# Expert tiles of 128 rows in 142 slots in place of 256-row tiles in 156 slots

## What was changed

Tiles have 128 rows. A slot still works on 256 rows and has two tiles, and there are 142 slots. For each bin the table first lists its full pairs of tiles, up to 96 slots in all; in these, both tiles have the same two experts and the matmuls of layer 1 stay 256 columns wide. The 128-row tiles left over fill the remaining 46 slots two at a time, each tile with its own pair of experts, and layer 1 there runs 128 columns wide. The rounds are 23 of 6 slots and one of 4. The weights are one tensor, and TensorE computes the addresses of a group of matmuls in a run of register additions ahead of it. It reads one packed table entry a slot instead of one every three slots. SyncE loads a slot's rows with two transfers of 128 rows. Pads are shorter (128 rows a bin), all are issued by SyncE, two behind the loads of each slot in rounds 1 to 3, and are waited for ahead of round 16's loads; the table is computed for 12 columns of 57 bins in place of 8 columns of 29.

```diff
-TILE = 256
-HALVES = TILE // P
+TILE = P
+HALVES = 2
 REGION = TOKENS + 2 * TILE
 EMPTY_ROW = NP // 2 * REGION
 ROWS = EMPTY_ROW + TILE
-SLOTS = TOKENS // TILE + NP
+SLOTS = (TOKENS // TILE + NP) // HALVES
 UNROLL = 6
 OUT_SLOTS = 3
 OUT_BUFS = 4
-ROUNDS = SLOTS // UNROLL
-GROUP = 3
-WINDOW = GROUP + 1
-GROUPS = UNROLL // GROUP
-COLS = GROUPS * WINDOW
-ENTRY = GROUPS + UNROLL
-assert SLOTS % UNROLL == 0 and UNROLL % OUT_SLOTS == 0 and ROUNDS <= P and ROWS < 2 ** 24
-assert P * (E * E) ** WINDOW <= 2 ** 31 and (E * E) ** WINDOW <= 2 ** 24
+ROUNDS = -(-SLOTS // UNROLL)
+TAIL = SLOTS - (ROUNDS - 1) * UNROLL
+PAIRED = 16
+PAD_ROUNDS = 3
+PADS_PER_SLOT = 2
+BINS = 2 * NP
+COLS = HALVES * UNROLL
+ENTRY = UNROLL + COLS
+assert TOKENS // TILE + NP == SLOTS * HALVES and 0 < TAIL < UNROLL and ROUNDS <= P and ROWS < 2 ** 24
...
-        "slot": UNROLL * p[:, None] + (GROUP * np.arange(GROUPS)[:, None] + np.arange(-1, GROUP)[None, :]).reshape(1, COLS),
-        "bin": row(np.arange(NP + 1)),
-        "tile0": row(np.append(np.where(sign > 0, first, first - (TILE - 1)), EMPTY_ROW)),
-        "tilestep": row(np.append(sign * TILE, 0)),
-        "experts": row([a * E + b for a, b in PAIRS] + [1]),
-        "packing": row(P * (E * E) ** (np.arange(COLS) % WINDOW)),
+        "slot": COLS * p[:, None] + np.arange(COLS)[None, :],
+        "bin": row(np.arange(BINS + 1)),
+        "tile0": row(np.tile(np.where(sign > 0, first, first - (TILE - 1)), 2)),
+        "tilestep": row(np.append(np.tile(sign * TILE, 2), 0)),
+        "experts": row([a * E + b for a, b in PAIRS] * 2 + [1]),
+        "packing": row((E * E) ** (np.arange(COLS) % HALVES)),
...
-        def write_pads(engine, bins, written):
+        def write_pads(engine, bins):
 
             for n in bins:
                 start = engine.value_load(pad_rows[0:1, n:n + 1], min_val=0, max_val=ROWS - TILE)
-                engine.dma_start(rows_dram[bass.ds(start, TILE), :].rearrange("(a p) c -> p a c", p=P),
-                                 pad_tile[:].unsqueeze(1).broadcast_to([P, HALVES, ROW])).then_inc(written, 16)
+                engine.dma_start(rows_dram[bass.ds(start, TILE), :], pad_tile[:]).then_inc(pads_written, 16)
...
             sp.wait_ge(count_steps, PAD_STEPS)
-            write_pads(sp, range(0, NP, 3)[:PADS_BEFORE], pads_written)
-
             sp.wait_ge(table_steps, 1)
             sp.dma_start(table[:].rearrange("a (r v) -> a r v", v=ENTRY), table_cols[0:ROUNDS, :]).then_inc(table_in, 16)
-            write_pads(sp, range(0, NP, 3)[PADS_BEFORE:], pads_written)
             sp.wait_ge(table_in, 16)
-            sp.wait_ge(empty_written, 16)
-            sp.wait_ge(pads_written, 16 * (NP - len(POOL_PADS)))
-            sp.wait_ge(pool_pads_written, 16 * len(POOL_PADS))
             for q in range(2):
                 sp.wait_ge(scattered[q], 16 * NB * IMAGES // 2)
                 sp.wait_ge(x1_saved[q], 16 * IMAGES // 2)
 
 
-            def tile_rows(i, s):
-                start = sp.value_load(table[0:1, bass.ds(i * ENTRY + (GROUPS + s), 1)], min_val=0, max_val=ROWS - TILE)
-
+            def slot_rows(i, s):
                 wait(sp, returned[s % OUT_SLOTS], given_back(i - 1, s + OUT_SLOTS))
-                sp.dma_start(row_in[s], rows_dram[bass.ds(start, TILE), :].rearrange("(a p) c -> p a c", p=P)
-                             ).then_inc(row_loaded[s], 16)
+                for n in range(HALVES):
+                    start = sp.value_load(table[0:1, bass.ds(i * ENTRY + (UNROLL + HALVES * s + n), 1)],
+                                          min_val=0, max_val=ROWS - TILE)
+                    sp.dma_start(row_in[s][:, n, :], rows_dram[bass.ds(start, TILE), :]).then_inc(row_loaded[s], 16)
 
             for s in range(UNROLL):
-                tile_rows(0, s)
-            with sp.Fori(1, ROUNDS) as i:
+                slot_rows(0, s)
+            for i in range(1, 1 + PAD_ROUNDS):
                 for s in range(UNROLL):
-                    tile_rows(i, s)
+                    slot_rows(i, s)
+                    at_pad = ((i - 1) * UNROLL + s) * PADS_PER_SLOT
+                    write_pads(sp, range(at_pad, min(at_pad + PADS_PER_SLOT, NP)))
+            with sp.Fori(1 + PAD_ROUNDS, PAIRED) as i:
+                for s in range(UNROLL):
+                    slot_rows(i, s)
+
+            sp.wait_ge(empty_written, 16)
+            sp.wait_ge(pads_written, 16 * NP)
+            with sp.Fori(PAIRED, ROUNDS - 1) as i:
+                for s in range(UNROLL):
+                    slot_rows(i, s)
+            for s in range(TAIL):
+                slot_rows(ROUNDS - 1, s)
...
             def turn_tile(i, s):
-
                 slot = s % UNROLL
-                pe.wait_ge(row_loaded[slot], (i + s // UNROLL) * 16 + 16)
-
-                for a in range(HALVES):
-                    mm = pe.transpose(banks[:, 6 + s % 2, a * P:(a + 1) * P], row_in[slot][:, a, 0:C], ident)
+                pe.wait_ge(row_loaded[slot], (i + s // UNROLL) * (HALVES * 16) + HALVES * 16)
+                for n in range(HALVES):
+                    mm = pe.transpose(banks[:, 6 + s % 2, n * P:(n + 1) * P], row_in[slot][:, n, 0:C], ident)
                 mm.then_inc(tile_turned, 1)
 
-            def layer1(i, s, offsets):
+            chosen = [[[pe.alloc_register(f"expert{r}{n}{m}") for m in range(2)] for n in range(HALVES)] for r in range(2)]
+            def read_experts(i, s):
+                packed = pe.value_load(table[0:1, bass.ds(i * ENTRY + s, 1)])
+                for n in range(HALVES):
+                    for m in range(2):
+                        pe.reg_alu(chosen[s % 2][n][m], packed, EXPERT_DIGIT[n][m], ALU.arith_shift_left)
+                for n in range(HALVES):
+                    for m in range(2):
+                        pe.reg_alu(chosen[s % 2][n][m], chosen[s % 2][n][m], (E - 1) * EXPERT_BYTES, ALU.bitwise_and)
+
+            def address(expert, block, low, last_first):
+                register = pe.alloc_register()
+                base = WEIGHTS_AT + block * BLOCK_BYTES + low * (EXPERT_BYTES // 2) + (EXPERT_BYTES // 2 - 2) * last_first
+                pe.reg_add(register, expert, base)
+                return register
+
+            def weight(register, block, low, last_first):
+                more = WEIGHTS_AT + (EXPERT_BYTES // 2 - 2) * last_first
+                base = more + block * BLOCK_BYTES + low * (EXPERT_BYTES // 2)
+                at = pe.snap(register, donate=True, min_val=base, max_val=base + (E - 1) * EXPERT_BYTES,
+                             guaranteed_mod_val=base % EXPERT_BYTES, out_of_modulus=EXPERT_BYTES)
+                return weights[:, bass.ds(at - more, EXPERT_BYTES // 2)].bitcast(F16)
+
+            def layer1(i, s, paired):
                 r = s % 2
                 pe.wait_ge(xl_ready, upto(i, s, more=1))
-                for m, off in enumerate(offsets):
+                for m in range(2):
                     wait(pe, gelu_ready, upto(i, s, 2, m - 1))
-                    for c in range(FC):
-                        o = hidden(m, c)
-                        hi, lo = w1[c][:, bass.ds(off, P)], w1[c][:, bass.ds(off + P, P)]
-                        pe.matmul(o, hi, xh[r], start=True, stop=False)
-                        pe.matmul(o, hi, xl[r], start=False, stop=False)
-                        mm = pe.matmul(o, lo, xh[r], start=False, stop=True)
+                    for n in range(1 if paired else HALVES):
+                        at = [[address(chosen[r][n][m], c, low, True) for low in range(2)] for c in range(FC)]
+                        part = slice(0, HALVES * P) if paired else slice(n * P, (n + 1) * P)
+                        for c in range(FC):
+                            o = hidden(m, c)[:, part]
+                            hi, lo = (weight(at[c][low], c, low, True) for low in range(2))
+                            pe.matmul(o, hi, xh[r][:, part], start=True, stop=False)
+                            pe.matmul(o, hi, xl[r][:, part], start=False, stop=False)
+                            mm = pe.matmul(o, lo, xh[r][:, part], start=False, stop=True)
                     mm.then_inc(h_ready, 1)
 
-            def layer2(i, s, offsets):
+            def expert_half(s, n, m, c, hi, lo):
+                a, b = (part[s % 2][m][:, (c * HALVES + n) * P:(c * HALVES + n + 1) * P] for part in (hh, hl))
+                o = result(s, n, m)
+                pe.matmul(o, a, hi, start=False, stop=False, skip_group_check=True)
+                pe.matmul(o, b, hi, start=False, stop=False, skip_group_check=True)
+                return pe.matmul(o, a, lo, start=False, stop=c == FC - 1, skip_group_check=True)
+
+            def layer2(i, s, paired):
                 r = s % 2
 
-                for m, off in enumerate(offsets):
-                    both = banks[:, 4 + r, :].rearrange("p (n t c) -> p n t c", n=HALVES, t=2)[:, :, m, :]
-                    bias = b2hl[:, bass.ds(off, C)].unsqueeze(1).broadcast_to([P, HALVES, C])
```

(170 more changed lines are left out.)

30 lines of the change are left out of this document (15 added, 15 removed).

## The computation

```python
def _L0_conv_ref(x, w1, b1, w2, b2):
    s = jnp.mean(x, axis=1)
    h = jax.nn.relu(s[:, None] * w1v[None, :, None, None] + b1[None, :, None, None])
    return x * jax.nn.sigmoid(jnp.einsum('bkhw,ck->bchw', h, w2m) + b2[None, :, None, None])

def _L0_ffn_ref(x, Wr, br, ln_g, ln_b, W1, b1, W2, b2):
    probs = jax.nn.softmax(xt @ Wr + br, axis=-1)
    top_p, top_idx = jax.lax.top_k(probs, 2)
    weights = top_p / top_p.sum(axis=-1, keepdims=True)
    xn = layernorm(xt)                                    # eps 1e-5
    xe = xn[None] * ln_g[:, None, :] + ln_b[:, None, :]
    h = jax.nn.gelu(jnp.einsum('end,edh->enh', xe, W1) + b1[:, None, :], approximate=False)
    y = jnp.einsum('enh,ehd->end', h, W2) + b2[:, None, :]
    return (weights[:, :, None] * chosen_two_of(y)).sum(axis=1)

x = x + _L0_conv_ref(_ln_c(x), ...)
t = _to_tokens(x)
t = t + _L0_ffn_ref(_ln_t(t), ...)
out = _from_tokens(t, x)
```

## Baseline

| | us |
|---|---|
| time, median of 3 | 1616.53 |
| lowest, highest | 1613.21, 1618.26 |
| the profiled execution, its time | 1614.37 |
| its span from first to last instruction | 1612.7 |

### One profiled run, no edit

How to read it: one execution, slowest core, us unless ns; L and a number is a source line. 1 busy time by engine, 2 the same in 40 slices (tenths; PEclk the granted TensorE clock), 3 DMA queues, 4 the chain that set the end, 5 groups by cost and what they waited for, 6 DMA issues and landing times.

```text
span 1612.7 us, 47322 instructions
## 1 busy us (share of the span) xinstructions
PE 1324.5 (82%) x13620; PEld 1132.2 (70%) x13621; DVE 1255.3 (78%) x3711; ACT 781.7 (48%) x1542; POOL 727.6 (45%) x653
## 2 busy tenths in 40 slices
PE   2964666676676518999999999999999999999655
PEld 1333444444444317999999999999999999999644
DVE  5379999989989846888888788888788888788543
ACT  1364546556555414555555555555555555555333
POOL 0056565555655652444444444444444444445300
PEclk9975566665665658999999999999999999999876
DMA  6021232323323241111111111111111111110299
GB/s 182 14 92 56 103 106 94 115 100 98 117 99 99 78 123 45 48 43 45 44 44 43 47 44 42 45 46 44 46 43 42 44 42 44 44 35 21 88 389 361
DMA packets 98618, 131.28 MB, mean 81 GB/s; under 512 B 16029, under 2 KB 69429, under 8 KB 98587
## 3 DMA queue, kind: packets, MB, share of 16 engines
q1 hardware_dynamic: 64603, 73.34, 15.0%
q0 software_dynamic: 18608, 35.36, 6.6%
q10 hardware_dynamic: 15376, 22.19, 3.8%
HBM read 59.26 MB, written 58.45 MB: 73 GB/s over the span
## 4 chain that ended last, share of the span: by engine, by line
PE 70%; DVE 14%; issue 5%; DMA 5%; ACT 4%; SPq 1%; DVEq 1%; POOL 0%; POOLq 0%; ACTq 0%
PE banks L547 9%; PE banks L567 9%; PE banks L569 9%; PE banks L568 9%; PE banks L549 9%; PE banks L548 8%; PE banks L504 5%; DMA arena<-expert_out 3%; DVE arena L761 3%; PE banks L518 3%; PE banks L536 2%; PE banks L560 2%; PE banks L493 1%; DVE small L761 1%; DVE bn L828 1%
## 5 line engine op out<-in xcount | busy, mean ns | idle before, releaser
L1158 POOL DMA_INDIRECT expert_out<-arena x312 | 427.0, 1369 | 491.1 <-DVE arena L764 429.2
L569 PE MATMUL banks<-w2hl,arena 128*128 x2496 | 434.3, 219 | 0.0
L567 PE MATMUL banks<-w2hl,arena 128*128 x2496 | 434.3, 219 | 0.0
L568 PE MATMUL banks<-w2hl,arena 128*128 x2496 | 434.2, 219 | 0.0
L761 DVE TENSOR_TENSOR arena<-arena 128x1024 f16<-128x1024 f32 (+2 forms) x352 | 396.5, 1126 | 11.9
L1137 POOL DMA_INDIRECT sorted_rows<-arena,pos x256 | 262.1, 1024 | 286.8 <-issue 157.0
L713 ACT ACTIVATE arena<-banks 128x1024 f32<-128x1024 f32 x312 | 319.5, 1024 | 142.8 <-PE banks L549 142.2
L547 PE MATMUL banks<-arena,w1hl 128*128 128x256 f16 x1248 | 341.6, 274 | 1.7 <-issue 0.3
L549 PE MATMUL banks<-arena,w1hl 128*128 128x256 f16 x1248 | 341.4, 274 | 0.0
L548 PE MATMUL banks<-arena,w1hl 128*128 128x256 f16 x1248 | 341.4, 274 | 0.0
L1079 DVE CAST arena<-arena 128x1024 f16<-128x1024 f32 x312 | 215.7, 691 | 157.7 <-ACT arena L713 157.7
(11 more groups left out here) (136 smaller groups left out, 1855.8 us busy)
## 6 DMA issues: line engine op xcount, KB each, us to landing
arena<-sorted_rows SPq DMA_DIRECT2D x156, 132.0 KB, 2.2
arena<-in_x SPq DMA_DIRECT2D x32, 512.0 KB, 3.7
residual<-arena SPq DMA_DIRECT2D x32, 512.0 KB, 3.0
arena<-expert_out SPq DMA_DIRECT2D x32, 512.0 KB, 7.3
out<-arena ACTq DMA_DIRECT2D x32, 512.0 KB, 6.2
expert_out<-arena POOLq DMA_INDIRECT x312, 2.3
residual<-in_L_ffn_W ACTq DMA_DIRECT2D x8, 512.0 KB, 9.3
sorted_rows<-arena,pos POOLq DMA_INDIRECT x256
```

Of the source, the lines that this page charges most:

```text
L567: pe.matmul(o, a, hi, start=False, stop=False, skip_group_check=True)
L568: pe.matmul(o, a, lo, start=False, stop=False, skip_group_check=True)
L569: mm = pe.matmul(o, b, hi, start=False, stop=c == FC - 1, skip_group_check=True)
L1158: pool.indirect_dma_start(tokens_dram[:, :], bass.IndirectOffsetOnAxis(ap=row_in[s][:, n, TOKEN:TOKEN + 1].bitcast(U32), axis=0), expert_o ...
```

## Expected

TensorE was taken to bound the expert stage, the other engines having room. From 1616.5 us, 80.5 for removed slots and 6 between the stages came off and 5 was added: 1535 us, 8 times in 10 between 1522 and 1565 us.

## Timing with the edit

Faster: a run takes 1.7% less time than it did.

| | us |
|---|---|
| before, median | 1615.1 |
| after, median of 4 (lowest, highest) | 1586.1 (1585.5, 1588.2) |
| ratio, 95% interval | 0.9825 (0.9812 to 0.9837) |
| span of the profiled execution, before and after | 1612.7, 1584.1 |

The kernel is faster, by 29.0 us, where about 80 were forecast; 1586.1 us lies above the range of 1522 to 1565 us.

A forecast was written before the change was run, and what follows sets the result against it.

The forecast's parts named there:

- TensorE bounds the expert stage, and a slot fewer is worth 5.75 us: Expert stage: TensorE itself sets the end; removing 14 of 156 slots at 5.75 us each saves 80.5 us.
- Narrow matmuls in layer 1 of the 46 single slots cost little: Layer 1, single slots: 48 narrow matmuls take 2.68 us against 2.62; with bias and register work 3 to 7 us.
- Between the stages, 6 us less: Between the stages: without the pads 11 us less, larger table operations and small steps 5 us more; net gain 6 us.
- Pads and doubled row loads cost nothing on SyncE: Pad writes and doubled row loads move to SyncE, which is several slots ahead; priced at nothing.
- Register work on TensorE is mostly hidden: Single slots of the expert stage: some exposed register work, priced with narrow and bias matmuls at 3 to 7 us in all.
- the strongest way to the other side: Expert stage: TensorE's sequencer cannot stay ahead; 0.65 us wait in each of 142 slots, 92 us, giving 1622 us; slower 0.05.

## Review

### Why the prediction was wrong

A slot is one pass over 256 rows: 96 paired slots, whose two tiles share their experts, and 46 single ones, whose two tiles have experts of their own. The turn is the place where one slot ends and the next begins; first come two transposes, then layer 1.

The main cause: of the time that 14 fewer slots should give back, the changed kernel loses 59 us to TensorE's sequencer, the part that reads its program and works out registers: it loads and decodes a table entry at the turn of every slot. With that read and decoding taken out of the slots, and everything else left, the kernel took 1526.7 us in place of 1586.1, and what the two gaps at each turn, ahead of the transposes and behind them, had grown by (averaged over whole rounds 0.18 and 0.23 us in a paired slot, 0.36 and 0.23 us in a single one) was gone. With the load alone taken out it took 1536.5 us: the load gives back 50 us, and the register operations on its value 10 more.

- **TensorE bounds the expert stage, and a slot fewer is worth 5.75 us.** Right. Without the read the paired slots took 5.74 us and the whole stage 820.7 us, where 142 times 5.75 us and 5 us for the single slots are 821.5.
- **Narrow matmuls in layer 1 of the 46 single slots cost little.** Right. Without the read a single slot took 5.81 and a paired one 5.74 us; the 0.07 us are 3 us in all. The 0.1 to 0.15 us put down for them included exposed register work.
- **Between the stages, 6 us less.** The sum came out, its parts in part by luck. Layer 1 began 6.3 us earlier (603.9 for 610.2 us). The table operations grew from 0.39 to 0.87 us each, as estimated, but the table left 3.2 us later and not 5; the wait from the table to the first load of rows fell by 11.4 us, for 11 forecast. That makes 8.2 us, and the loads of the first two slots took 1.9 us of it back.
- **Pads and doubled row loads cost nothing on SyncE.** Right for the rounds: between 620 and 1480 us no matmul waits for rows, and without the read the paired slots are flat to 0.01 us. It missed the start, where the transposes of the second slot waited 1.79 us for its rows in place of 0.35.
- **Register work on TensorE is mostly hidden.** This is the step that failed. It was priced at 3 to 7 us, together with the narrow matmuls; measured were 59 us for the read and its decoding and 3 us for the narrow matmuls. A wait of 0.65 us in each slot was named as the strongest way to the other side, but with a chance of 5% for slower. The trace after has 0.37 us more in a paired slot (6.14 against 5.77 us) and 0.63 us more in a single one (6.40), 35.5 and 29 us over 96 and 46 slots. That way names TensorE's sequencer, rightly, and blames the number of register operations: with all of the address operations kept and only the read taken out the gaps were gone, so their number alone is not the cause. It is the load whose value the next instructions need, and what stands right behind it.

The shortfall against the forecast is 51 us, less than 59, mainly because the kernel without the read did better than the forecast. The kernel before lost 0.26 us at each turn of a round, some 6 us, and this too is gone with no read left in the loop.

Why the load costs so much here is told by where it was put. With the read of the next slot moved to the middle of layer 1 the kernel took 1552.6 us. Behind 12 matmuls of 256 columns the read cost nothing (paired slots 5.74 us); at the same place behind 24 of 128 columns, which take as long (1.34 for 1.31 us), TensorE stood still for it, 0.65 us from one matmul to the next in place of 0.06. With the load left ahead of the transposes and the decoding moved behind them, the kernel took 1590.2 us, and the transposes went out without a gap: the gap stood behind the decoding.
What stays open: why the kernel before hides its reads. Reading the table once a slot there, 156 times, cost 8 us only (1621.6 against 1613.3), and five turns of six showed no gap. The read and its decoding stood ahead of the transposes there too, so their order isn't the reason. That kernel makes four register operations on the value where the changed kernel makes eight, and spreads its address operations among the matmuls in place of making them in a run ahead of each group. Which of the two leaves it more lead wasn't tried; the frequency of the read alone doesn't explain the loss.

### What to carry to other kernels

Where an engine is never idle, price a register load whose value is needed at once by the place where it stands, and not by the number of instructions: in the middle of layer 1 the same load cost nothing behind wide matmuls and 0.6 us behind narrow ones. Read the table entry for the next step behind the longest instructions (here 1586.1 us became 1552.6). One load for several entries, as the kernel before has it, wasn't tried in the changed kernel. When instructions get smaller (here 256 columns to 128), look again at what their length used to hide.

### What the runs showed of the hardware

A table entry that TensorE's sequencer reads and decodes at the turn of a slot cost 0.40 us a paired slot and 0.59 us a single one (6.14 and 6.40 us against 5.74 and 5.81 without it), though 48 narrow matmuls, some 2.7 us of work, stand ahead of it in the program. The idle time appears in no wait of the profile except as "issue": 60.4 us on the weight loads between 620 and 1480 us, against 6.9 before.

The branch at the end of a loop's round showed only where a read or a decoding stood behind it: the turn of a round cost 0.26 us more than other turns in the kernel before, some 0.45 us more in the changed kernel, and nothing with the read out of the loop (5.74 us at every turn).

Matmuls of 128 columns ran at 0.056 us and those of 256 at 0.109 us, with a weight load each, so halving the tile cost 0.07 us a slot and no more (5.81 against 5.74 us without the read).
